# A graph layer on eight cores: shorter, paced transfers for the last two row blocks

### Which function is being tuned?

```python
# x: (8192, 64) f32; adj: (8192, 8192) f32 of zeros and ones; W: (64, 128) f32
h = maximum(layernorm(x), 0)
deg = sum(adj, axis=1)
nb = adj @ h / maximum(deg, 1)
out = x + relu(concat([h, nb], axis=1) @ W.T)
```

### What was edited?

The third block's 64 tiles come in eight transfers of 8 instead of four of 16, the fourth block's in twelve of 8 down to 2 instead of ten of 16 down to 2. From transfer 24 on (the first of the third block) the issuing queue also waits, ahead of each transfer, until the third one in front of it has landed on all DMA engines. The lists of what VectorE adds and TensorE sums follow the new cut, and the third block's finish is put one transfer earlier.

```diff
--- before.py
+++ after.py
@@ -9,26 +9,29 @@
-LOADS = ((4,) * 16, (8,) * 8, (16,) * 4, (16, 12, 9, 7, 5, 4, 4, 3, 2, 2))
+LOADS = ((4,) * 16, (8,) * 8, (8,) * 8, (8, 8, 8, 8, 7, 5, 4, 4, 4, 3, 3, 2))
+
+PACED_FROM = 24
+PACE = 3
 X_CHUNKS = (8, 8, 16, 16, 16)
 ADDED = tuple((0, k) for k in (5, 6, 7, 9, 10, 12, 13, 14, 15)) \
     + tuple((1, k) for k in (0, 1, 2, 4, 5, 6)) \
-    + tuple((2, k) for k in (0, 1, 2)) \
-    + tuple((3, k) for k in (0, 1, 2, 3, 4, 5, 6, 7))
+    + tuple((2, k) for k in (0, 1, 2, 3, 4, 5, 6)) \
+    + tuple((3, k) for k in (0, 1, 2, 3, 4, 5, 6, 7, 8, 9))
 DEGREES = (
     [((0, k), "load", k, 0, 4) for k in (0, 1, 2, 3, 4, 8, 11)] + [((1, 1), "sum", 15, 0, 4)],
     [((1, 3), "load", 3, 0, 8), ((1, 7), "sum", 6, 0, 8), ((1, 7), "load", 7, 0, 8)],
-    [((2, 3), "sum", 2, 0, 16), ((2, 3), "load", 3, 0, 16)],
-    [((3, 1), "load", 0, 12, 16), ((3, 3), "sum", 2, 7, 12), ((3, 6), "sum", 4, 4, 7),
-     ((3, 8), "sum", 7, 0, 4), ((3, 8), "load", 8, 0, 2), ((3, 9), "load", 9, 0, 2)],
+    [((2, 7), "sum", 6, 0, 8), ((2, 7), "load", 7, 0, 8)],
+    [((3, 7), "sum", 4, 5, 8), ((3, 11), "sum", 9, 0, 5), ((3, 11), "load", 10, 0, 3),
+     ((3, 11), "load", 11, 0, 2)],
 )
 TURN_AFTER = ((1, 2), (2, 0), (3, 0))
-FINISH_AFTER = ((1, 3), (2, 1), (3, 2))
+FINISH_AFTER = ((1, 3), (2, 1), (3, 1))
 def gnn_layer(nc: bass.Bass, x: bass.AP, adj: bass.AP, w: bass.AP, out: list):
@@ -163,6 +166,8 @@
                 if i >= SLOTS + all_added[0]:
                     sp.wait_ge(loads_added, i - SLOTS + 1)
+                if i >= PACED_FROM:
+                    sp.wait_ge(*landed(i - PACE))
                 src = adj[before:before + P * width(i)].rearrange("(p e) -> p e", p=P)
                 sp.dma_start(loaded(i), src).then_inc(slot_landed[i % SLOTS], 16)
                 before += P * width(i)
```

### What did one profiled run look like?

One profiled execution on the slowest core, in us unless ns is written; L12 is line 12 of the kernel. 1 busy time (PEld: TensorE's weight loads), 2 busy tenths in 40 slices (PEclk: granted clock), 3 DMA queues, 4 the chain that ended last, 5 costly groups with the idle time before them and its releaser, 6 DMA issues.

```text
span 119.7 us, 1812 instructions; the slowest of 8 cores (117.2 to 119.7 us)
## 1 busy us (share of the span) xinstructions
PE 84.5 (71%) x772; PEld 42.2 (35%) x772; DVE 71.7 (60%) x96; ACT 12.1 (10%) x23; POOL 1.3 (1%) x13
## 2 busy tenths in 40 slices
PE   0000006999999999695655959994899679878971
PEld 0000003224223323131211437651459668766740
DVE  0001948959679689999984277675700980058832
ACT  4000272040300320000000110000011000000000
POOL 4000000000000000000000000000000000000000
PEclk9999999999999999999999999999999999999999
DMA  3969999999999999999999999999999989999200
GB/s 93 254 226 333 328 307 369 298 353 345 361 320 315 364 356 339 326 359 348 342 320 350 353 348 350 323 348 334 367 334 339 309 255 308 325 326 333 88 0 11
DMA packets 6343, 36.09 MB, mean 301 GB/s; under 512 B 960, under 2 KB 1728, under 8 KB 2496
## 3 DMA queue, kind: packets, MB, share of 16 engines
q1 hardware_dynamic: 6192, 35.92, 90.4%
q10 hardware_dynamic: 144, 0.07, 0.2%
HBM read 35.72 MB, written 0.26 MB: 300 GB/s over the span
## 4 chain that ended last, share of the span: by engine, by line
DMA 57%; DVE 28%; ACT 4%; PE 4%; issue 4%; SPq 1%; DVEq 0%
DMA ring<-adj 48%; DMA x_sb<-x 9%; DVE acc L300 6%; DVE h L259 4%; DVE neg_mean L257 4%; DVE var L267 4%; DVE h L279 3%; ACT sq L202 3%; PE agg L365 2%; DVE rstd L274 1%; SPq L167 1%; ACT std L207 1%; PE quarters L382 1%; DVE corr L277 1%; DVE neg_mean L258 1%
## 5 line engine op out<-in xcount | busy, mean ns | idle before, releaser
L365 PE MATMUL agg<-ring,h 128*64 128x128 f32 (+2 forms) x512 | 62.8, 389 | 10.3 <-DMA ring<-adj 10.3
L365 PEld LDWEIGHTS agg<-ring,h 128*64 128x64 f32 x512 | 31.1, 138 | 42.8 <-issue 21.6
L300 DVE TENSOR_TENSOR acc<-acc,ring 128x2048 f32<-128x2048 f32 (+5 forms) x18 | 32.7, 1817 | 6.1 <-DMA ring<-adj 5.0
L300 DVE TENSOR_TENSOR acc<-ring 128x2048 f32<-128x2048 f32 (+1 forms) x4 | 8.6, 2157 | 17.5 <-DMA ring<-adj 17.5
L411 PE MATMUL h_tr<-ident,h 128*128 128x128 f32 x4 | 1.1, 428 | 18.9 <-DVE h L279 18.9
L382 PE MATMUL quarters<-ring,ones 128*32 128x512 f32 (+2 forms) x136 | 12.8, 464 | 1.1 <-DMA ring<-adj 1.0
L257 DVE TENSOR_REDUCE neg_mean<-x_sb 128x16 f32<-128x1024 f32 (+1 forms) x5 | 5.0, 999 | 11.6 <-DMA x_sb<-x 11.6
L230 ACT COPY quarters_sb<-quarters 128x128 f32<-128x128 f32 (+2 forms) x4 | 1.5, 373 | 67.7 <-PE quarters L382 67.7
L411 PEld LDWEIGHTS h_tr<-ident,h 128*128 128x128 f32 x4 | 0.7, 216 | 18.8 <-issue 18.8
L267 DVE TENSOR_REDUCE var<-sq 128x16 f32<-128x1024 f32 (+1 forms) x5 | 5.0, 1003 | 3.4 <-ACT sq L202 3.4
L202 ACT ACTIVATE sq<-h 128x1024 f32<-128x1024 f32 (+1 forms) x5 | 4.4, 886 | 25.3 <-DVE h L259 25.3
(11 more groups left out here) (31 smaller groups left out, 19.2 us busy)
## 6 DMA issues: line engine op xcount, KB each, us to landing
ring<-adj SPq DMA_DIRECT2D x29, 1024.0 KB, 28.1
x_sb<-x SPq DMA_DIRECT2D x1, 2048.0 KB, 10.8
ring<-adj SPq DMA_DIRECT2D x1, 768.0 KB, 33.8
ring<-adj SPq DMA_DIRECT2D x1, 576.0 KB, 34.0
ring<-adj SPq DMA_DIRECT2D x2, 256.0 KB, 24.8
ring<-adj SPq DMA_DIRECT2D x1, 448.0 KB, 31.2
ring<-adj SPq DMA_DIRECT2D x1, 320.0 KB, 30.3
ring<-adj SPq DMA_DIRECT2D x2, 128.0 KB, 16.9
```

Source lines behind the costliest of these rows:

```text
L300: nc.vector.tensor_tensor(acc[b][:, 0:width(i)], so_far, loaded(i), ALU.add).then_inc(loads_added, upto - counted[0])
L365: last = nc.tensor.matmul(agg[b][half * D:(half + 1) * D, 0:W], h[:, tile * D:(tile + 1) * D], loaded(i)[:, t * W:(t + 1) * W], start=(til ...
```

### What were the times without the change?

| what | value |
|---|---|
| time, median of 3 | 122.84 us (122.78 to 122.88) |
| the profiled execution: its time | 121.67 us |
| the profiled execution: span of the slowest core (2) | 119.7 us |
| spans of the eight cores | 117.2 to 119.7 us |
| busy: PE, VectorE, ScalarE | 71%, 60%, 10% of the span |
| DMA | 36.09 MB, mean 301 GB/s |
| chain that ended last | DMA 57%, VectorE 28%, ScalarE 4%, PE 4% |

### What happened to the run time?

Run time went up by 3.1%.

The changed kernel takes 126.66 us (median of 4, 125.6 to 127.3) where the kernel before takes 122.81 us: a ratio of 1.031, 95% interval 1.023 to 1.039, so 3.1% slower. The forecast was 121.4 us and faster.

What follows compares the result with a forecast made beforehand. The DMA stream was taken to set the last stage's pace. With 2.1 us for short transfers and 0.5 us for engines' waiting, the last landing came near 114.3, the result at 116.5 instead of 117.9: 1.4 saved, 121.4 us, range 119.8 to 123.3.

Steps and rivals of the forecast that it cites:

- the round trip of a transfer of 8 tiles: Paced last stage: 0.33 us issue, 2.1 fixed, 1.6 data, 4.0 us together, fitting within 4.8 us of stream.
- The engines' waiting on each other: Paced last stage: DMA engines run about 1.9 us apart; 0.5 us was charged for their waiting.
- the strongest way to be slower: Last stage: 1.9 us returns at every wait, 5.5 us lost, about 123.8 us; chance of slower 0.24.
- The short transfers at the end: Last seven transfers: the round trip does not fit, so they end 2.1 us later than the stream alone would.
- The gain in the tail: Behind the stream's end: VectorE and PE keep pace, so 2.2 us of work remains where the span ended 6.2 us later.
- the late landing at 108.22 us: Last block: its second transfer, issued 34 us earlier, completes only then; VectorE adds from there until 114.65.
- the forecast's 2.2 us: Work left behind the last landing, from PE's last counting matmuls at 115.69 to the last result at 117.89.

### Why was the prediction wrong?

**The main cause.** The kernel became 3.1% slower because the wait on the third transfer in front leaves at most three transfers of 512 KB, 1.6 MB, in flight, and these do not cover the round trip: the time from a landing to the landing of the transfer that it releases. The stream of the last two blocks (from the landing of the second block's last transfer to the very last landing) grew from 25.8 to 31.8 us, and the tail behind it (to the end of the last result) shrank only by 1.6 us. The same cut with no wait is 0.8% faster than the kernel before (0.992, 0.987 to 0.997); with the wait on the fourth transfer in front it is level (0.998, 0.994 to 1.003); on the sixth, 0.8% faster again (0.992, 0.988 to 0.996). The new cut is not what costs, nor is waiting: the depth is.

**The step that failed: the round trip of a transfer of 8 tiles.** The forecast put it at 4.0 us (2.1 us of that from a store of 32 KB), less than the 4.8 us of stream that three such transfers hold, and concluded that transfers of 8 tiles lose nothing. In the changed kernel the profile has 5.7 us from issue to landing (median), and the twelve transfers of 8 tiles took 22.5 us, 2.8 us more than with six in flight (19.7). The landing records of its transfers 27 to 35 (all of 8 tiles; medians over the cores) split the 5.7: 3.9 us from issue to the landing on the first of the 16 DMA engines, and 1.8 us more to the last. The forecast's 4.0 us are met by the first engine; the wait asks for the last. That its terms were right is not shown by this: no run splits the 3.9 us into a fixed part, data, and queueing behind the two transfers in front.

Three in flight are 3 x 524,288 bytes in 5.7 us, 276 GB/s, and the twelve transfers were moved at 279 GB/s (6.29 MB in 14.8 + 7.7 us). That these two agree says only that the queue always held three; that the depth decides is shown by the other depths. With four in flight the round trip is 4.5 + 2.0 us, 2.10 MB in 6.5 us are 323 GB/s, and 317 were moved; with six 320, with no wait 319. So four fill the engines and three do not.

The Trainium skill, in "DMA: Bandwidth & Descriptors", section "Why a DMA increments its semaphore by 16 and not by 1", says that the engines of one DMA finish independently and that only the full count of 16 means that all data has landed. The trace agrees: first and last engine are 1.8 us apart here, and the landing that a wait sees is the later one. The section "Anatomy of one DMA" of the same page of the Trainium skill puts a DMA that GpSimd issues at about 2.0 us and its bytes at 436 GB/s, which for 512 KB gives an estimate of 3.2 us; the 5.7 us measured here, for a DMA that SyncE issues behind two others, up to the landing on all engines, are well beyond that, and the measurement decides.

**The engines' waiting on each other: seen, and then priced too low.** The forecast read from the kernel before that engines run about 1.9 us apart, charged 0.5 us for that in its sum, and gave the return of it at every wait (5.5 us over the stage) as the strongest way to be slower, with 123.8 us. This second reading is what happened: between the first and the last engine's landing lay 2.9 us in the kernel before (median of the transfers 27 to 36) and still 1.8 us in the changed one (transfers 27 to 35). The price of 123.8 us does not follow from the forecast's own terms: 5.5 us in place of the 0.5 make 126.4 us, and in place of the 2.1 us for the short transfers as well 124.3. That 126.4 is near the measured 126.66 is in part luck, as the same sum has a gain in the tail that is too large. With the wait at the twelve transfers of 8 tiles alone the kernel is 2.5% slower than before (1.017 to 1.033), at the eight shorter ones behind them alone 1.4% (1.005 to 1.024).

**The short transfers at the end: right in kind and near in size.** The forecast took 2.1 us for the last seven transfers. The part of the stream behind the transfers of 8 tiles (eight transfers, 32 tiles) took 9.1 us with three in flight and 6.6 us with six, 2.5 us more.

**The gain in the tail: right in kind, too large in size.** The forecast said that VectorE would no longer run behind the landings, and that of 6.2 us behind the end of the stream 2.2 us of work would be left: 4.0 us gained. VectorE's last add ended 1.3 us after the last landing before and 1.0 us ahead of it in the changed kernel (medians of the cores), as forecast. But the tail shrank only from 4.6 to 3.0 us, by 1.6. On the core that the forecast read, the last landing was at 112.65 us, 5.2 us ahead of the end, and not near 111.7; the late landing at 108.22 us was that of the last block's third transfer (9 tiles), not of its second. And the forecast's 2.2 us begin with 4 counting matmuls (0.34 us), where the new list of degrees leaves more behind the last landing: 10 (0.62 us) on the core whose stream ended last.

The pacing is not needed for most of this gain. With the new cut and no wait the tail is 3.1 us, and VectorE's last add ends 0.4 us after the last landing. With the old cut and the wait on the third transfer in front the tail is 2.7 us, but the stream grew by 2.0 us, and the time stayed as it was (0.999, 0.996 to 1.003). In the changed kernel 1.6 us stand against the 6.0 us that the stream lost.

**The cut.** Half-size transfers could have been slower as such. The Trainium skill's page "DMA: Bandwidth & Descriptors", section "Bandwidth", advises transfers of 1 MiB and more, by measurements of DMAs that GpSimd issues. No run here shows a loss from the halves where enough of them are queued: with six in flight the stream took 25.9 us, before, with mostly larger transfers in this stage, 25.8 us. And no depth of pacing that was tried gained anything over the same cut with no wait: both it and the wait on the sixth transfer in front stand at 0.992 of the time before.

### What carries over to other kernels?

Pace a queue by the bytes in flight, not by the count of transfers: they must cover the measured round trip up to the last engine's landing, which here was 5.7 us and at 325 GB/s asks for 1.9 MB (an estimate from these two numbers), where three half-megabyte transfers hold 1.6 MB and four, which were enough, 2.1. When the transfers get shorter towards the end of a stream, the count has to grow: the wait at the last eight transfers alone, all under 512 KB, cost 1.4%. And a time from issue to landing that was built on a small store was too short here (4.0 us for 5.7); add the spread of the engines under load, which the landing records will show. Last, try the cut without the wait first: here it had the whole gain.

### What was not expected of the hardware?

How sharp the step is: from three to four transfers in flight (512 KB each for the first twelve, less behind them) the stream of 8.4 MB went from 31.8 to 27.5 us.

Also, TensorE's clock fell in the changed kernel, behind waits for DMA. On the slowest core of the changed kernel the granted clock was 0.59 of full in the stretch from 117 to 120 us, a mixture of the 1.2 and 2.4 GHz levels; TensorE had waited for DMA in most of the gaps from 108 us on and stood idle 1.15 us right before. The same 20 matmuls that count the last columns took 1.43 us there, and 0.85 us with the same cut and six transfers in flight, where the slowest core's chain of waits reads:

```profile
113.89 0.85 PE quarters L387 x20
114.74 0.37 PE agg L370 x4
```

It is not the cause of the result. The paced transfers were issued 0.07 to 0.10 us behind the landing that they waited for, so a slower TensorE did not hold the stream. And another core of the changed kernel ended its last result at 122.77 us, the slowest at 122.72 us, and on that other core the last four matmuls took 0.37 us, as in the kernel with six in flight, and not the 0.55 us of the slowest core:

```profile
116.82 3.42 DMA ring<-adj
120.24 0.04 issue
120.28 0.62 PE quarters L387 x10
120.91 0.37 PE agg L370 x4
```

There the stream alone was that late: its last landing is at 120.24 us.
